# Router logits of a conditioned mixture-of-experts layer: conditioning times (x times router) in place of (conditioning times x) times router

## The chip, the cores and the metric

One core of a Trainium2 chip runs the kernel. Times are device microseconds; a run's time is that of one execution, and the time of a kernel is the median over its runs. Less is better. The profile's engines are PE (TensorE, matmuls), PEld (its weight loads), DVE (VectorE), ACT (ScalarE), POOL (GpSimd) and SP (SyncE).

## The reference

x is 32 x 32 x 256 in float32. Each batch picks a 32 x 32 matrix out of a table of 200 by its index, and the rest is a mixture-of-experts layer with a shared part, on 1024 tokens of 256:

```python
w = weights[conditions]                        # (32, 32, 32)
y = jnp.einsum('bct,bcd->bdt', x, w)           # (32, 32, 256): 1024 tokens of 256
probs = softmax(y @ w_router)                  # 16 experts
top_w, top_i = top_k(probs, 4)                 # top_w normalised to sum 1
g = silu(y @ we1[e]) * (y @ we3[e]) * cw       # 16 experts, hidden size 128
moe_out = sum over e of g @ we2[e]
shared = silu(y @ ws1) * (y @ ws3) @ ws2       # hidden size 512
out = x + shared / 5 + moe_out * 4 / 5
```

## The kernel before

**Layout.** x lies in `acc`, 128 partitions (4 batches x 32 channels) by 8 tiles by 256. The gathered 32 x 32 matrices are put on the diagonals of eight 128 x 128 blocks, `cond_bd`: GpSimd gathers them (L417), SyncE writes them out (L349), and four DMAs bring them back as blocks (`block_in`, two on SyncE's and two on ScalarE's queue). A matmul of a tile's x with its block gives y.

**Start.** TensorE runs `WARM` matmuls of 512 columns on zeros until the blocks are in. Then it makes y's columns (`y_ps`, the features in partitions, two halves of tokens h by two halves of features k), which ScalarE copies to `y_hi` (rounded to the format of fast float32 matmuls) and VectorE completes with `y_lo`, the rest. The logits come from `y_hi` and `y_lo` times a router split the same way (`wr_pair`), 32 matmuls at L854; VectorE adds the two parts (L634), takes the top four by maxima and indices (L636, L640) and makes `mask`, the chosen experts.

**Routing.** TensorE then makes the token rows of y (`token_rows`, four pairs of tiles, L861), which ScalarE copies to `y_row` and writes to `y_of` in HBM. `ranks` (L871, L874) counts the tokens ahead of each token at its experts; VectorE makes the slots (`slot_i`), the one-hot rows `row_hot` (32 instructions, L700) and `tile_hot`; ScalarE makes `dest_hot` out of it. `choices` (32 matmuls, L883) inverts the permutation, which gives `token_i` and `back_i`; GpSimd's 32 gathers of token rows (L444) wait for `token_i`. VectorE's `item_bounds` and `item_rows` make the table of (expert, tile) items, which TensorE spreads (L889).

**Shared part.** `gate_up(s, m)` is six matmuls of 512 columns (step s, m = 0 gate and 1 up), `down(s)` the product behind it; `shared_silu` on ScalarE and `gated` on VectorE stand between them. Of eight steps four are done among the routing and four at the end. `high(n)` on ScalarE and `low(n)` on VectorE split the weights n.

**Expert loop.** Pairs of items, 24 in all: transposes of the gathered rows (`turn_pair`, L950), gate and up products, SiLU, transposes, down products, a merge on VectorE (L791); scatters to `result` (L451) and the combination of the four results of each token follow.

Every engine runs its own instructions in the order in which they are written, and waits are on semaphores that other engines raise. So the order in each engine's block is the schedule. The PSUM banks are shared by name: `row_ps` is `down_ps[0]`, `gate_ps[1]` and `up_ps[1]`; `y_ps` is `gate_ps` and `up_ps`; `rank_ps` and `dest_ps` lie in `down_ps[1][1]`.

## Time and profile before

| | us |
|---|---|
| median of 3 runs | 171.56 |
| lowest, highest | 169.83, 173.35 |
| the profiled execution's own time | 168.37 |
| its span in the profile | 166.4 |

The span is what the profile covers, from the first to the last instruction; the execution's own time has 2 us more around it. The times at the rows are counted from the span's start, and all are of this one execution. Its mean granted TensorE clock was 0.969 of full speed.

### The profile page before, as it was taken

The page shows a single profiled execution, that of the slowest core. Times are in us where ns is not written, and L with a number is a line of the kernel's source. Part 1 is how long each engine was busy: PE and PEld are TensorE (multiplying, and loading weights), DVE is VectorE, ACT ScalarE, POOL GpSimd, SP SyncE. Part 2 cuts the span into 40 slices and gives each one's busy share as a digit, 9 for nine tenths or more (in the row PEclk, how much of TensorE's full clock was granted, in tenths as well). Part 3 has the DMA queues.
Part 4 walks back from the last instruction along what each step waited for, and adds up shares of the span by engine and source line. Part 5 has one row for each costly group of instructions (what it writes and reads, how often), then busy time and mean ns, then how long its engine had stood idle before and what let it go on. Part 6 is the DMA issues. An engine that isn't in the chain of part 4 may idle for free.

```text
span 166.4 us, 2807 instructions
## 1 busy us (share of the span) xinstructions
PE 141.2 (85%) x816; PEld 118.0 (71%) x816; DVE 102.0 (61%) x271; ACT 67.5 (41%) x158; POOL 66.3 (40%) x79
## 2 busy tenths in 40 slices
PE   6979999898849789979897798987799989997840
PEld 2439988686738478959786697976799868885730
DVE  1305769988269965656858759672657464116993
ACT  3006258995425243251632353372533222159200
POOL 0600000007747764745546626644556667200000
PEclk9999879999999999999999999999789999999995
DMA  2626889999354555766655443434341212299433
GB/s 63 224 63 160 274 267 332 267 279 320 112 142 142 176 166 157 214 189 192 202 179 167 158 182 133 161 133 152 128 160 72 119 63 99 83 383 418 197 116 126
DMA packets 23741, 29.81 MB, mean 179 GB/s; under 512 B 4112, under 2 KB 20496, under 8 KB 23600
## 3 DMA queue, kind: packets, MB, share of 16 engines
q1 hardware_dynamic: 19632, 19.86, 35.9%
q0 software_dynamic: 3120, 8.52, 15.8%
q10 hardware_dynamic: 976, 1.26, 2.4%
q8 instruction: 7, 0.11, 0.3%
q14 instruction: 6, 0.05, 0.1%
HBM read 17.58 MB, written 6.42 MB: 144 GB/s over the span
## 4 chain that ended last, share of the span: by engine, by line
PE 44%; DVE 12%; another core or an unknown queue 10%; DMA 10%; ACT 9%; issue 8%; POOL 3%; DVEq 1%; POOLq 1%; ACTq 0%; SPq 0%
PE up_ps L997 12%; PE down_ps L1013 8%; PE down_ps L912 5%; PE gate_ps L950 4%; POOL result L451 3%; PE down_ps L975 2%; DMA raw<-result 2%; PE down_ps L854 2%; DVE acc L809 2%; DMA itok_rows<-in_itok_B 2%; PE down_ps L861 2%; ACT sil L554 2%; ACT raw L566 2%; DMA g<-in_L_cond_weights,cond_idx 2%
## 5 line engine op out<-in xcount | busy, mean ns | idle before, releaser
L444 POOL DMA_INDIRECT store_t<-y_of,token_i x32 | 32.3, 1009 | 49.6 <-DVE token_i L709 29.8
L451 POOL DMA_INDIRECT result<-store_t,back_i x32 | 31.1, 972 | 22.4 <-DVE store_t L791 14.0
L1013 PE MATMUL down_ps<-w,gt 128*128 x94 | 25.2, 389 | 7.8 <-ACT gt L546 7.8
L791 DVE SCALAR_TENSOR_TENSOR store_t<-down_ps,valid,store_t 128x256 f32 x47 | 21.5, 457 | 9.4 <-DVE store_t L791 3.4
L997 PE MATMUL up_ps<-w_hi,x_hi 128*128 x78 | 24.4, 312 | 2.8 <-DVE x_lo L757 1.6
L1013 PEld LDWEIGHTS down_ps<-w,gt 128*128 128x128 f32 x94 | 16.1, 189 | 11.6 <-issue 10.3
L997 PE MATMUL up_ps<-w_hi,x_lo 128*128 x78 | 22.4, 287 | 0.0
L997 PE MATMUL up_ps<-w_lo,x_hi 128*128 x78 | 22.3, 286 | 0.0
L554 ACT ACTIVATE sil<-up_ps 128x256 f32<-128x256 f32 (+1 forms) x24 | 9.2, 383 | 31.9 <-remote 15.6
L762 DVE TENSOR_TENSOR g<-sil,up_ps 128x256 f32<-128x256 f32 (+1 forms) x24 | 9.9, 410 | 17.5 <-ACT sil L554 12.0
L997 PEld LDWEIGHTS up_ps<-w_hi,x_hi 128*128 128x128 f32 x78 | 15.3, 196 | 4.0 <-issue 3.7
L546 ACT ACTIVATE gt<-down_ps 128x256 f32<-128x256 f32 (+1 forms) x24 | 9.1, 378 | 21.3 <-PE down_ps L975 13.8
L997 PEld LDWEIGHTS up_ps<-w_hi,x_lo 128*128 128x128 f32 x78 | 15.4, 197 | 0.0
L997 PEld LDWEIGHTS up_ps<-w_lo,x_hi 128*128 128x128 f32 x78 | 15.2, 195 | 0.0
L757 DVE TENSOR_TENSOR x_lo<-gate_ps,x_hi 128x512 fp32r<-128x512 f32 (+1 forms) x20 | 13.4, 670 | 2.2 <-ACT x_hi L550 1.7
L950 PE MATMUL gate_ps<-ident,xt 128*128 128x128 f32 x94 | 14.6, 278 | 0.0
L950 PEld LDWEIGHTS gate_ps<-ident,xt 128*128 128x128 f32 x94 | 12.0, 143 | 2.4
L625 DVE TENSOR_TENSOR g<-sil,up_ps 128x512 f32<-128x512 f32 x8 | 5.5, 683 | 11.3 <-PE up_ps L899 6.6
L550 ACT ACTIVATE x_hi<-gate_ps 128x512 fp32r<-128x512 f32 (+1 forms) x20 | 11.7, 584 | 0.0
L610 DVE TENSOR_TENSOR w_lo<-raw,w_hi 128x512 fp32r<-128x512 f32 x17 | 11.1, 692 | 0.0
L836 PE MATMUL down_ps<-sil 128*128 128x512 f32 x16 | 9.3, 745 | 1.5 <-DVE sil L580 1.5
L912 PE MATMUL down_ps<-w,g 128*128 128x256 f32 x32 | 7.7, 388 | 3.4 <-issue 2.8
(153 smaller groups left out, 243.5 us busy)
## 6 DMA issues: line engine op xcount, KB each, us to landing
xt<-store_t SPq DMA_DIRECT2D x43, 128.0 KB
raw<-in_L_ffn_we SPq DMA_DIRECT2D x30, 128.0 KB, 3.4
w<-in_L_ffn_we SPq DMA_DIRECT2D x4, 512.0 KB
raw<-result SPq DMA_DIRECT2D x4, 512.0 KB, 4.9
w_lo<-result SPq DMA_DIRECT2D x4, 512.0 KB, 8.1
acc<-in_x SPq DMA_DIRECT2D x2, 512.0 KB, 5.0
y_of<-store_t ACTq DMA_DIRECT2D x1, 1024.0 KB, 5.8
out<-acc SPq DMA_DIRECT2D x3, 256.0 KB, 2.1
```

The lines of the kernel that those rows point to most:

```text
L444: pool.indirect_dma_start(xs[:, j, :], None, y_of, bass.IndirectOffsetOnAxis(ap=token_i[:, j:j + 1], axis=0),).then_inc(tile_in[j % TT], 16)
L451: pool.indirect_dma_start(result, bass.IndirectOffsetOnAxis(ap=back_i[:, j:j + 1], axis=0), merged[:, j, :], None,).then_inc(result_out[j ...
L550: act.activation((x_hi[:, b, :, :] if n >= PLAIN else x_f[b])[:, 0:m, :], xt_ps[b][:, 0:m, :], ACT.Copy).then_inc(t_x_hi, 1)
L554: act.activation(t_sil[:, b, 0:m, :], gu_ps[b][:, 0:m, 0:H], ACT.Silu).then_inc(t_silu, 1)
L610: dve.tensor_tensor(low_of(n), raw_at[n], high_of(n).bitcast(F32), ALU.subtract).then_inc(dve_lo, 1)
L757: dve.tensor_tensor(x_lo[:, b, 0:m, :], xt_ps[b][:, 0:m, :], x_hi[:, b, 0:m, :].bitcast(F32), ALU.subtract).then_inc(t_x_lo, 1)
L762: dve.tensor_tensor(t_gated[:, b, 0:m, :], t_sil[:, b, 0:m, :], gu_ps[b][:, 0:m, H:2 * H], ALU.mult).then_inc(t_g, 1)
L791: dve.scalar_tensor_tensor(out=into, in0=out_ps[n % 2][:, h, :], scalar=valid[:, it:it + 1], in1=into, op0=ALU.mult, op1=ALU.add).then_inc ...
L912: last = pe.matmul(down_ps[h][j][:, i * D:(i + 1) * D], g[:, h, c:c + P], w2_shared(s // 2), start=(s in (0, 1, STEPS, STEPS + 1) and i == ...
L950: last = pe.transpose(xt_ps[b][:, h, k * P:(k + 1) * P], xt[:, r, h, k * P:(k + 1) * P], ident[:, :])
L997: last = pe.matmul(gu_ps[b][:, h, :], (x_hi, x_lo)[a][:, b, h, k * P:(k + 1) * P], pair_of(w, experts[h], k), start=(m == 0), stop=(m == 3 ...
L1013: last = pe.matmul(out_ps[b][:, h, :], gt[:, b, h, :], w2_of(experts[2 + h]), start=True, stop=True)
```

## The change

The logits y times router are made as conditioning times (x times router). While the conditioning is on its way, TensorE transposes x (16 transposes into `y_ps`), ScalarE and VectorE copy that to `x_t`, and TensorE multiplies it by the router in float32 (16 matmuls of 16 columns); VectorE copies the 64 columns of each half to `xw`. With the blocks there, 8 matmuls of `cond_bd` and `xw` give the logits, and VectorE reads them in PSUM. The split router and the reduction go, and the warm-up matmuls are four instead of eight. GpSimd makes the identity ahead of the gather of the conditioning.

The order changes with it. On TensorE: logits, y's columns of half 0, two pairs of token rows, ranks, the other two pairs, a wait for ScalarE's four copies of rows, y's columns of half 1, then the shared steps; the choices stand behind `gate_up(2, 1)` instead of ahead of it. On VectorE `y_low(0)` stands behind the mask, `low(0)` behind the slots, `y_low(1)` behind `tile_hot`, `low(1)` behind the first eight `row_hot`, and `gated(0)` behind sixteen of them instead of eight. On ScalarE the row copies and the split of y are interleaved, with the split of half 1 behind the write of `y_of`.

```diff
--- before.py
+++ after.py
@@ -43,7 +43,7 @@
     RING = 3
     LAG = 3
     SRING = 4
-    WARM = 8
+    WARM = 4
     DIAG_ROUND = 17
     PLAIN = 4
     LATE = 3
@@ -95,7 +95,6 @@
         y_lo = sb("y_lo", [P, KD, T], F32R)
         store_t = sb("store_t", [P, E + TILES, D])
         wr = sb("wr", [P, KD, E])
-        wr_pair = sb("wr_pair", [P, KD, 2, E], F32R)
         ident = sb("ident", [P, P])
         raw = sb("raw", [P, E - LATE, WC])
         xt = sb("xt", [P, RING, 2, D])
@@ -145,11 +144,12 @@
 
         y_row = xs[:, 0:TT, :]
         cond_bd = early(8, 4).rearrange("p (t c) -> p t c", c=P)
+        x_t = early(16, 8).rearrange("p (k t) -> p k t", k=KD)
         row_hot = early(16, 8).bitcast(BF16).rearrange("p (n r) -> p n r", r=P)
         tile_hot = early(24, 2).bitcast(BF16).rearrange("p (n j) -> p n j", j=TILES)
         dest_hot = early(26, 6).bitcast(BF16).rearrange("p (n m j) -> p n m j", m=3, j=TILES)
         small = early(13, 3)
-        lg = small[:, 0:TT * E].rearrange("p (t e) -> p t e", e=E)
+        xw = small[:, 0:TT * E].rearrange("p (t e) -> p t e", e=E)
         top_v = small[:, 128:128 + 8 * TT].rearrange("p (t k) -> p t k", k=8)
         top_i = small[:, 192:192 + 8 * TT].bitcast(U32).rearrange("p (t k) -> p t k", k=8)
         slot_te = small[:, 256:256 + TT * E].rearrange("p (t e) -> p t e", e=E)
@@ -189,7 +189,7 @@
         down_ps = [[ctx.enter_context(nc.psum_tensor(f"down_ps{h}{j}", [P, HALF], F32)) for j in range(2)]
                    for h in range(2)]
         y_ps = [[gate_ps[h], up_ps[h]] for h in range(2)]
-        lg_ps = [down_ps[1][h][:, 0:TH * 2 * E] for h in range(2)]
+        xw_ps, lg_ps = ([b[:, 0:TH * E].rearrange("p (t e) -> p t e", e=E) for b in banks] for banks in down_ps)
         rank_ps = down_ps[1][1]
         dest_ps = down_ps[1][1][:, 0:3 * TILES].rearrange("p (m j) -> p m j", m=3)
         item_ps = down_ps[1][1][:, 3 * TILES:3 * TILES + 4 * ITEMS_UP].rearrange("p (m n) -> p m n", m=4)
@@ -216,8 +216,12 @@
         cond_done = sem("cond_done")
         y_hi_done = sem("y_hi_done")
         y_lo_done = sem("y_lo_done")
-        wr_hi_done = sem("wr_hi_done")
-        wr_lo_done = sem("wr_lo_done")
+        ident_done = sem("ident_done")
+        x_turned = sem("x_turned")
+        x_t_act = sem("x_t_act")
+        x_t_dve = sem("x_t_dve")
+        xw_done = sem("xw_done")
+        xw_kept = sem("xw_kept")
         lg_done = sem("lg_done")
         row_done = sem("row_done")
         row_out = sem("row_out")
@@ -413,6 +417,10 @@
         @block.gpsimd
         def _(pool):
             pool.iota(part_i[:, :], pattern=[[0, 1]], base=0, channel_multiplier=1).then_inc(part_done, 1)
+            pool.memset(ident[:, :], 1.0).then_inc(ident_done, 1)
+            pool.wait_ge(ident_done, 1)
+            pool.affine_select(out=ident[:, :], in_=ident[:, :], compare_op=ALU.is_equal, fill=0.0, base=0,
+                               pattern=[[-1, P]], channel_multiplier=1).then_inc(ident_done, 1)
             pool.wait_ge(idx_done, 1)
             pool.indirect_dma_start(
                 cond_g, None, cond_rows, bass.IndirectOffsetOnAxis(ap=cond_idx[:, 0:1], axis=0),
@@ -420,14 +428,11 @@
 
             pool.iota(count_i[:, :], pattern=[[1, TILES]], base=0, channel_multiplier=0).then_inc(const_done, 1)
             pool.iota(count_w, pattern=[[1, P]], base=0, channel_multiplier=0).then_inc(const_done, 1)
-            pool.memset(ident[:, :], 1.0).then_inc(const_done, 1)
             pool.memset(tri[:, :], 1.0).then_inc(const_done, 1)
             pool.memset(ones[:, :], 1.0).then_inc(const_done, 1)
             pool.memset(ones_f[:, :], 1.0).then_inc(const_done, 1)
             pool.memset(ones_e[:, :], 1.0).then_inc(const_done, 1)
-            pool.wait_ge(const_done, 7)
-            pool.affine_select(out=ident[:, :], in_=ident[:, :], compare_op=ALU.is_equal, fill=0.0, base=0,
-                               pattern=[[-1, P]], channel_multiplier=1).then_inc(const_done, 1)
+            pool.wait_ge(const_done, 6)
             pool.affine_select(out=tri[:, :], in_=tri[:, :], compare_op=ALU.is_gt, fill=0.0, base=0,
                                pattern=[[1, P]], channel_multiplier=-1).then_inc(const_done, 1)
 
@@ -458,8 +463,9 @@
             act.dma_start(wr[:, :, :], w_router.rearrange("(p k) e -> p k e", k=KD)).then_inc(wr_in, 16)
             act.wait_ge(counted, 1)
             act.activation(early_exp[:, 1:2], early_exp[:, 0:1], ACT.Exp)
-            act.wait_ge(wr_in, 16)
-            act.activation(wr_pair[:, :, 0, :], wr[:, :, :], ACT.Copy).then_inc(wr_hi_done, 1)
+            for h in range(2):
+                act.wait_ge(x_turned, KD * h + 1)
+                act.activation(x_t[:, 0, h * HALF:(h + 1) * HALF], y_ps[h][0][:, :], ACT.Copy).then_inc(x_t_act, 1)
 
             act.wait_ge(cond_kept, 16)
             act.wait_ge(zeroed, 1)
@@ -478,22 +484,28 @@
                 act.activation(merged[:, 2 * m:2 * m + 2, :], part[:, 0:1].rearrange("p (a b) -> p a b", a=1).to_broadcast((P, 2, D)),
                                ACT.Copy, scale=0.0).then_inc(t_zero, 1)
 
-            for h in range(2):
+            def split_y(h):
                 for k in range(KD):
                     act.wait_ge(cond_done, KD * h + k + 1)
                     act.activation(y_hi[:, k, h * HALF:(h + 1) * HALF], y_ps[h][k][:, :], ACT.Copy).then_inc(y_hi_done, 1)
-            high(0)
-            high(1)
-            for j in range(4):
-                if j == 1:
-                    act.wait_ge(diff_done, 1)
-                    act.activation(top_e[:, :, :], top_d[:, :, :], ACT.Exp).then_inc(exp_done, 1)
+
+            def keep_rows(j):
                 act.wait_ge(row_done, j + 1)
-
                 act.activation(y_row[:, 2 * j:2 * j + 2, :].rearrange("p i (k c) -> p i k c", k=KD),
                                row_ps[j][:, :].rearrange("p (i c k) -> p i k c", i=2, k=KD), ACT.Copy).then_inc(row_out, 1)
+
+            split_y(0)
+            keep_rows(0)
+            act.wait_ge(diff_done, 1)
+            act.activation(top_e[:, :, :], top_d[:, :, :], ACT.Exp).then_inc(exp_done, 1)
+            keep_rows(1)
+            high(0)
+            keep_rows(2)
+            keep_rows(3)
             act.wait_ge(row_out, 4)
             act.dma_start(y_of.rearrange("(p t) d -> p t d", t=TT), y_row).then_inc(y_kept, 16)
+            split_y(1)
+            high(1)
 
             for n in HI_ROWS:
                 high(n)
@@ -588,8 +600,6 @@
                                      op0=ALU.mult, op1=ALU.add).then_inc(idx_done, 1)
             dve.memset(cond_bd, 0.0).then_inc(zeroed, 1)
             dve.memset(item_e_i[:, :, :], 0).then_inc(zeroed, 1)
-            dve.wait_ge(wr_hi_done, 1)
-            dve.tensor_tensor(wr_pair[:, :, 1, :], wr[:, :, :], wr_pair[:, :, 0, :].bitcast(F32), ALU.subtract).then_inc(wr_lo_done, 1)
 
             done = [0]
 
@@ -601,15 +611,23 @@
                 step(ins)
                 dve.wait_ge(route, done[0])
 
-            dve.wait_ge(const_done, 9)
+            for h in range(2):
+                dve.wait_ge(x_turned, KD * h + 2)
+                dve.tensor_copy(x_t[:, 1, h * HALF:(h + 1) * HALF], y_ps[h][1][:, :]).then_inc(x_t_dve, 1)
+            dve.wait_ge(const_done, 7)
+            dve.wait_ge(ident_done, 2)
             step(dve.tensor_copy(count_r[:, :], count_w))
             step(dve.tensor_copy(sums[:, 0, :], ones_e[:, :]))
+            for h in range(2):
+                r = slice(TH * h, TH * h + TH)
+                dve.wait_ge(xw_done, h + 1)
+                dve.tensor_copy(xw[:, r, :], xw_ps[h]).then_inc(xw_kept, 1)
 
             def low(n):
                 dve.wait_ge(act_hi, turn[n] + 1)
                 dve.tensor_tensor(low_of(n), raw_at[n], high_of(n).bitcast(F32), ALU.subtract).then_inc(dve_lo, 1)
 
-            for h in range(2):
+            def y_low(h):
                 for k in range(KD):
                     dve.wait_ge(y_hi_done, KD * h + k + 1)
                     r = slice(h * HALF, (h + 1) * HALF)
@@ -624,20 +642,14 @@
                     dve.wait_ge(down_done, 3 if s == 3 else s - 1)
                 dve.tensor_tensor(g[:, h, :], sil[:, h, :], up_ps[h][:, :], ALU.mult).then_inc(g_done, 1)
 
-            low(0)
-
-
             for h in range(2):
-                lg_v = lg_ps[h].rearrange("p (t m e) -> p t e m", e=E, m=2)
-                r = slice(TH * h, TH * h + TH)
                 dve.wait_ge(lg_done, h + 1)
-                chain(dve.tensor_reduce(lg[:, r, :], lg_v, AX.X, ALU.add))
                 for t in range(TH * h, TH * h + TH):
-                    step(dve.max(top_v[:, t, :], lg[:, t, :]))
+                    step(dve.max(top_v[:, t, :], lg_ps[h][:, t % TH, :]))
             dve.wait_ge(route, done[0])
             dve.tensor_tensor(top_d[:, :, :], top_v[:, :, 0:TOP_K], top_v[:, :, 0:1].to_broadcast((P, TT, TOP_K)), ALU.subtract).then_inc(diff_done, 1)
             for t in range(TT):
-                step(dve.max_index(top_i[:, t, :], top_v[:, t, :], lg[:, t, :]))
+                step(dve.max_index(top_i[:, t, :], top_v[:, t, :], lg_ps[t // TH][:, t % TH, :]))
             dve.wait_ge(route, done[0])
             chain(dve.tensor_tensor(pick[:, :, :, :], count_i[:, 0:E].bitcast(U32).rearrange("p (a b e) -> p a b e", a=1, b=1).to_broadcast((P, TT, TOP_K, E)),
                                     top_i[:, :, 0:TOP_K].rearrange("p t (k a) -> p t k a", a=1).to_broadcast((P, TT, TOP_K, E)), ALU.is_equal))
@@ -645,8 +657,7 @@
                 chain(dve.tensor_tensor(picks[:, :, :, :], pick[:, :, 0:2, :], pick[:, :, 2:4, :], ALU.add))
                 dve.tensor_tensor(mask[:, :, :], picks[:, :, 0, :], picks[:, :, 1, :], ALU.add).then_inc(mask_done, 1)
 
-            low(1)
-
+            y_low(0)
 
             dve.wait_ge(rank_done, 1)
             rank_v = rank_ps[:, 0:(TT + 1) * E].rearrange("p (t e) -> p t e", e=E)
@@ -660,6 +671,8 @@
             with nc.allow_low_precision(reason="whole numbers"):
                 dve.tensor_reduce(slot_i[:, :, :], picked[:, :, :, :], AX.X, ALU.add).then_inc(slot_done, 1)
 
+            low(0)
+
             dve.wait_ge(slot_done, 1)
             slots = slot_i[:, :, :].rearrange("p t k -> p (t k)")
             step(dve.tensor_scalar(row_i[:, :], slots, P - 1, None, ALU.bitwise_and))
@@ -699,9 +712,12 @@
                 for n in range(TT * c, TT * c + TT):
                     dve.tensor_scalar(row_hot[:, n, :], count_r[:, :], row_f[:, n:n + 1], None, ALU.is_equal).then_inc(row_hot_done, 1)
 
+            y_low(1)
             rows_hot(0)
+            low(1)
+            rows_hot(1)
             gated(0)
-            for c in range(1, TOP_K):
+            for c in range(2, TOP_K):
                 rows_hot(c)
             gated(1)
             dve.wait_ge(inverted, 1)
@@ -834,39 +850,52 @@
             pe.wait_ge(warm_ready, 1)
             for i in range(WARM):
                 pe.matmul(row_ps[0][:, :], warm[:, 0:P], warm, start=True, stop=True)
-            pe.wait_ge(cond_in, 16 * Q)
+            def x_cols(t, k):
+                return acc[:, t, :].rearrange("p (c k) -> p k c", k=KD)[:, k, :]
+
+            pe.wait_ge(ident_done, 2)
             for h in range(2):
                 pe.wait_ge(x_in[h], 16)
                 for k in range(KD):
                     for t in range(TH * h, TH * h + TH):
                         c = (t % TH) * P
-                        last = pe.matmul(y_ps[h][k][:, c:c + P], acc[:, t, :].rearrange("p (c k) -> p k c", k=KD)[:, k, :], cond_bd[:, t, :],
-                                         start=True, stop=True)
+                        last = pe.transpose(y_ps[h][k][:, c:c + P], x_cols(t, k), ident[:, :])
+                    last.then_inc(x_turned, 1)
+            pe.wait_ge(wr_in, 16)
+            for h in range(2):
+                pe.wait_ge(x_t_act, h + 1)
+                pe.wait_ge(x_t_dve, h + 1)
+                for t in range(TH * h, TH * h + TH):
+                    for k in range(KD):
+                        last = pe.matmul(xw_ps[h][:, t % TH, :], x_t[:, k, t * P:(t + 1) * P], wr[:, k, :], start=(k == 0), stop=(k == KD - 1))
+                last.then_inc(xw_done, 1)
+
+            pe.wait_ge(cond_in, 16 * Q)
+            for h in range(2):
+                pe.wait_ge(xw_kept, h + 1)
+                for t in range(TH * h, TH * h + TH):
+                    last = pe.matmul(lg_ps[h][:, t % TH, :], cond_bd[:, t, :], xw[:, t, :], start=True, stop=True)
+                last.then_inc(lg_done, 1)
+
+            def y_columns(h):
+                for k in range(KD):
+                    for t in range(TH * h, TH * h + TH):
+                        c = (t % TH) * P
+                        last = pe.matmul(y_ps[h][k][:, c:c + P], x_cols(t, k), cond_bd[:, t, :], start=True, stop=True)
                     last.then_inc(cond_done, 1)
-
-            pe.wait_ge(wr_hi_done, 1)
-            pe.wait_ge(wr_lo_done, 1)
-            for h in range(2):
-                for k in range(KD):
-                    for m, (y, ready) in enumerate(((y_hi, y_hi_done), (y_lo, y_lo_done))):
-                        pe.wait_ge(ready, KD * h + k + 1)
-                        for t in range(TH * h, TH * h + TH):
-                            last = pe.matmul(lg_ps[h][:, (t % TH) * 2 * E:(t % TH + 1) * 2 * E], y[:, k, t * P:(t + 1) * P],
-                                             wr_pair[:, k, :, :].rearrange("p m e -> p (m e)"),
-                                             start=(k == 0 and m == 0 and t == TH * h), stop=(k == KD - 1 and m == 1), skip_group_check=True)
-                last.then_inc(lg_done, 1)
 
             def token_rows(j):
                 for i in range(2):
                     last = pe.matmul(row_ps[j][:, i * D:(i + 1) * D], cond_bd[:, 2 * j + i, :], acc[:, 2 * j + i, :], start=True, stop=True)
                 last.then_inc(row_done, 1)
 
-            for j in range(4):
-                token_rows(j)
+            y_columns(0)
+            token_rows(0)
+            token_rows(1)
 
             def ranks():
                 pe.wait_ge(mask_done, 1)
-                pe.wait_ge(const_done, 9)
+                pe.wait_ge(const_done, 7)
                 m = mask[:, :, :].rearrange("p t e -> p (t e)")
                 pe.matmul(rank_ps[:, 0:TT * E], tri[:, :], m, start=True, stop=False, skip_group_check=True)
                 for t in range(TT):
@@ -916,18 +945,21 @@
                     last.then_inc(down_done, 1)
 
             ranks()
+            token_rows(2)
+            token_rows(3)
+            pe.wait_ge(row_out, 4)
+            y_columns(1)
             for s in range(2):
                 pe.wait_ge(dve_lo, 1)
-                if s == 1:
-                    pe.wait_ge(row_out, 4)
+                pe.wait_ge(y_lo_done, KD * (s + 1))
                 gate_up(s, 0)
                 gate_up(s, 1)
             pe.wait_ge(w_2_in, 16)
             down(0)
             pe.wait_ge(dve_lo, 2)
             gate_up(2, 0)
+            gate_up(2, 1)
             choices()
-            gate_up(2, 1)
             gate_up(3, 0)
             gate_up(3, 1)
             item_rows()
```

## Rows read from the trace of the kernel before

**Rows 1.** The page's head.

```profile
span 166.4 us, 2807 instructions
```

**Rows 2.** The chain that ended last, 11 to 45 us: start us, us, what.

```profile
9.64 2.08 DMA store_t<-cond_of
...
12.97 0.94 PE up_ps L843 x8
...
15.80 3.48 PE down_ps L854 x32
19.28 3.20 PE down_ps L861 x8
...
23.65 0.86 PE up_ps L861 x4
...
24.57 0.29 PE down_ps L874 x8
...
31.08 1.97 PE down_ps L912 x8
33.05 1.39 PE gate_ps L899 x6
34.44 1.38 PE down_ps L883 x32
...
41.14 3.65 PE down_ps L912 x16
```

**Rows 3.** Timeline of the warm-up: start us, us, engine, line, operation.

```profile
5.94 0.19 PEld L836 LDWEIGHTS down_ps<-sil 128*128 128x128 f32 x1 [0.50 <-issue]
6.37 0.19 PEld L836 LDWEIGHTS down_ps<-sil 128*128 128x128 f32 x1 [0.24 <-issue]
...
9.80 0.19 PEld L836 LDWEIGHTS down_ps<-sil 128*128 128x128 f32 x1 [0.24 <-issue]
...
1.52 9.30 PE L836 MATMUL down_ps<-sil 128*128 128x512 f32 x16 [1.52 <-DVE sil L580]
```

**Rows 4.** A window of 1 us: engines, PEclk, DMA share, GB/s.

```profile
7.00:8.00 1.00, 1.00 (x3) 0.38 (x2) 0.31 (x2) 0.00 (x0) 0.32 (x2) 1.00 0.00 0
```

**Rows 5.** Windows again, for the granted clock, third number from the end.

```profile
15.50:19.10 3.60, 3.60 (x35) 3.60 (x33) 2.59 (x8) 1.75 (x3) 0.00 (x0) 1.00 0.80 242
...
19.60:19.80 0.20, 0.20 (x2) 0.11 (x2) 0.17 (x3) 0.00 (x0) 0.00 (x0) 0.50 0.88 302
...
23.00:23.20 0.20, 0.20 (x2) 0.17 (x2) 0.20 (x1) 0.12 (x1) 0.00 (x0) 1.00 1.05 323
```

**Rows 6.** Timeline of TensorE at the first logits.

```profile
15.56 0.60 PE L854 MATMUL down_ps<-wr_pair,y_hi 128*128 128x32 f32 x4
```

**Rows 7.** The chain in the expert loop: transposes at full and half clock.

```profile
113.46 0.44 PE gate_ps L950 x4
...
118.64 0.82 PE gate_ps L950 x4
```

**Rows 8.** Timeline of VectorE around the routing.

```profile
17.07 0.68 DVE L610 TENSOR_TENSOR w_lo<-xt,w_hi 128x512 fp32r<-128x512 f32 x1
...
19.32 0.29 DVE L634 TENSOR_REDUCE store_t<-down_ps 128x64 f32<-128x128 f32 x1 [0.92 <-PE down_ps L854]
...
22.52 0.22 DVE L646 TENSOR_TENSOR mask<-sil 128x128 bf16<-128x128 bf16 x1
...
28.95 1.40 DVE L700 TENSOR_SCALAR store_t<-store_t 128x128 bf16<-128x128 bf16 x8
```

**Rows 9.** Timeline of ScalarE: a row copy, and the load of SiLU's table.

```profile
20.81 0.60 ACT L493 ACTIVATE store_t<-down_ps 128x512 f32<-128x512 f32 x1 [2.81 <-PE down_ps L861]
...
27.28 1.28 ACT L507 ACT_TABLE_LOAD   x1
```

**Rows 10.** Timeline: GpSimd's first gather, and VectorE's last gated step of the routing.

```profile
37.08 1.01 POOL L444 DMA_INDIRECT store_t<-y_of,token_i  x1 [29.76 <-DVE token_i L709]
...
47.32 0.69 DVE L625 TENSOR_TENSOR g<-sil,up_ps 128x512 f32<-128x512 f32 x1 [4.65 <-remote]
```

## The prediction

> **What bounds the kernel now.** I read the page's head first [rows 1], then the chain of waits from the conditioning's arrival to the first transposes of the expert loop [rows 2]. The reader is to see one chain there, and almost all of it is TensorE: the conditioning blocks land (11.7 us), then come y's columns, the logits, the token rows, the ranks (24.5), two shared steps, the first down product, one gate product, the choices (ended 35.8), and after a VectorE chain and the item table's matmul the down products (from 41.1 on), with the loop over expert pairs at 44.8. The gathers start right behind the choices: GpSimd's first stands at 37.1 [rows 10]. The chain names no DMA between the blocks and 44.8, so weights aren't waited for. All behind 44.8 is untouched by the diff. So the question is by how much the end of the choices moves; item table, down products and loop follow it at a fixed distance.
>
> **TensorE's clock in this stretch.** The granted clock is full while y's columns and the logits run, falls to half (1.2 GHz) at 19.6 and is back at 2.4 GHz at 23.0 [rows 5]. Before the fall TensorE did 32-column matmuls from 15.56 on [rows 6], 4.0 us earlier; before the rise it did 256-column token rows from 19.1 on, 3.8 us earlier. In the loop, four transposes took 0.44 us at full clock and 0.82 at half [rows 7], so work bound by weight loads also pays: 0.11 us and 0.205 us a record. The warm-up begins at half too: its first seven of sixteen records take until 6.8, the rest 0.43 us each [rows 3].
>
> **The change part by part, ahead of the conditioning.**
> - Four warm-up matmuls instead of eight, two records each: the eighth load is at 6.37; the sixteenth is at 9.80 and its matmul's end at 10.8, 1.0 us behind it [rows 3], so the eighth ends at 7.4. Loads are 0.43 us apart and a matmul follows the one ahead a little before that one's end, so I let the next work begin at 7.2.
> - Sixteen transposes of x. x is in: the DMA share is 0 in 7 to 8 us [rows 4]. 16 x 0.11 = 1.75, to 8.95.
> - Four copies of 128x512 out of PSUM, two on ScalarE (0.60, as in rows 9) and two on VectorE (the nearest row is the subtraction of this size, 0.68 [rows 8]). The first half's are done by 8.9 and the second's by 9.9, under TensorE's work. ScalarE's new waits stand ahead of its two conditioning DMAs: its copies end at 9.3, and the blocks' way starts at 9.6 at the latest [rows 2]. A shift of some 0.1 us is hidden, since TensorE comes to the blocks only at 12.5; were x later than 7.2, these DMAs, and the weight loads that SyncE queues behind the blocks, would be later by as much.
> - x times router: sixteen float32 matmuls of 16 columns, two records each as for y's columns. The nearest row is the logits' 32 records in 3.48 [rows 2], 0.11 each; it could be the 0.118 of y's columns (8 records in 0.94). I take the first, the same 128x128 weight load with narrow moving data: 32 x 0.11 = 3.5, to 12.5. So the arrival of the blocks at 11.7 no longer sets anything; that loses 0.8 us.
> - ident on GpSimd ahead of the indirect gather: two short instructions where it waits for the index anyway: nothing. wr_pair's two go, on engines that wait there. The router load is waited for by TensorE alone, at 8.95.
>
> **From the blocks to the ranks.** The new logits are 8 matmuls, 16 records, 1.8 us, against 3.5. Their result goes to VectorE's maxima straight from PSUM, without the reduction [rows 8]. From the logits' end (19.28) to the mask's (22.74) are 3.46 us, less the reduction's 0.31: 3.15; reading PSUM may add up to 0.1 to each of 16 small instructions, bound 0 to 1.6 us, and I take 0 since TensorE is later. TensorE does y's first half (16 records, 1.88 at full clock) and two pairs of token rows (8 records, 1.72 by the up_ps row [rows 2]) before the ranks.
>
> **From the ranks to the choices.** This stretch gets longer, 11.3 us (24.5 to 35.8) before. Counted from the ranks' start: ranks 0.35; the other four token rows 1.72; the new wait for row_out, one ScalarE copy, 0.60 [rows 9], with all of TensorE's y and shared work queued behind it; y's second half 1.88 (4.6 now); four gate and up products of 1.4 [rows 2] (10.2). The down product waits for gated(0), which on VectorE now stands behind y_low(1), two rows_hot of 8 (1.35 each) and low(1): slot_i is there at 2.75, low(0) and tile_hot's chain bring 5.1, y_low(1) waits for ScalarE's last y_hi and ends at 6.5, and the rest with gated(0) ends at 10.6. silu(0) behind four high copies and a table load of 1.28 [rows 9] is there at 9.6. So down starts at 10.75, ends at 12.7 (1.97 [rows 2]); gate_up(2, 0) and, new ahead of the choices, gate_up(2, 1) take 2.8; the choices 1.4: 16.9 us. The row_hot work ends at 13.3 and isn't last. The stretch costs 5.6 us more than before. Behind the choices TensorE has 1.4 us less to do, but the item table waits for VectorE's chain (35.8 to 41.1 with its matmul), so that gives nothing back.
>
> **The sum by clock.** At full clock throughout: logits 12.5 to 14.3, y 16.2, rows 17.9 (mask 17.5), choices' end 34.8; VectorE's y_low(0), now between mask and ranks, can add 0.6 through gated(0). Against 35.8 that is a gain of 0.4 to 1.0, I take 0.5. But the stretch of narrow work now lasts from 8.95 to 14.3, longer than the 4.0 us after which the clock fell in the trace. I let it fall at 12.95: 4 records of the logits are done, 12 take 0.205 each, to 15.4; y's 16 records take twice 0.1175, to 19.2; the wide work has then lasted 3.8 us and the clock is back; token rows to 20.9; choices' end 37.8. That is +2.0 us, with both clock losses counted: 3.0 us in the new kernel, while the old one's loss on the token rows (5.2 us from 19.28 to 24.5, against 16 records x 0.215 = 3.4; 1.8) is already in its 24.5. The trace's execution took 168.37 us (span 166.4): 168.4 + 2.0 = 170.4. The median of the runs is 171.56, so on that scale 173.6, 1.2% more. The runs spread from 169.8 to 173.4, and a difference of some 2% is what such a measurement can tell.
>
> **Transposes and the clock.** In the trace's loop the transposes stand among matmuls of 256 columns and the clock holds, so no row shows what transposes alone do. The Trainium skill ("TensorE: Matmul & The Clock Gate", Part 4: PE-mode transpose) says that the full clock doesn't engage for transposes, since they don't count as TensorE's activity in the same way. This trace neither bears it out nor speaks against it.
>
> **The rivals.**
> - B, the narrow stretch begins with the transposes. From 7.2 the same 4.0 us end at 11.2: 20 records of x times router are done, 12 take 0.205 (13.7), the logits 3.3 (16.9), y 3.8 (20.7), rows 1.7: choices' end 39.3, +3.5, 175.1. If the clock never rises properly on four warm-ups and falls right behind the transposes, nearly all 32 + 16 + 16 records are at half: +5.5, 177. For it: less wide work (7.2 instead of 10.8 us) and more narrow. By the rule of the Trainium skill's page named above it would be this one. Chance 0.22.
> - C, the other side: the clock holds. Then -0.5, 171.1. The point from which it decides: each us at half costs half a us, so below 1 us at half the new kernel is not slower. For it: the x work is followed by the conditioning matmuls at once, where TensorE idled before from 10.8 [rows 3] to 11.7. Against: the one fall in this stretch came on just such narrow work. Chance 0.2.
> - D, routing earlier and a stall gone. VectorE waits 4.65 us before gated(3) at 47.3 [rows 10], of which 2.5 lie behind the end of the down products at 44.8, and the profile names no releaser. If this hangs on what happens to be in flight, it may go with another order: C and 2.5 more, 168.6. Chance 0.1.
> - The change as I sum it, +2.0: chance 0.42. The rest, 0.06, is an order that goes wrong elsewhere, on either side.
>
> **How the numbers follow.** Forecast 173.6. The range takes in D's upper part and B's worse form: 168.8 to 178. Slower by over 2% (175.0) is most of B, a part of the forecast's case where the clock falls earlier by the phase of a run: 0.31. Faster by over 2% (168.1) is D at its best and the unknown: 0.1. Within: 0.59.
>
> **What the profile after would show.** Transposes at 7.2 and x times router's last record by 12.5; the granted clock at 0.5 from about 13 to 19; logits' end at 15.4; ranks at 21 instead of 24.5, yet the choices' end at 37.8 and the first gather at 39. I am wrong if the clock holds (then C), if TensorE idles ahead of the choices for VectorE's row_hot, or if the loop's start doesn't follow the choices at 9.0 us.

## The result, and the profile after

Ten runs each on one chip: 173.5 us median after (171.63 to 175.72), 170.86 before (167.75 to 173.35). The ratio is 1.0195, with a 95% interval of 1.0109 to 1.028: the change costs about 2%. Ratios leave disturbed runs out, so they need not equal the quotient of the medians. The profiled execution of after took 173.56 us; its page begins with the span, 5.4 us longer than before's [rows 1]:

```profile
span 171.8 us, 2862 instructions
```

The chain that ended last, kernel after (start us, us, what). It answers to [rows 2]; L852 is the warm-up, L862 x's transposes, L870 x times router, L877 the logits, L884 y's columns, L889 the token rows, L903 the ranks, L928 the shared gate and up products, L941 the down products, L912 the choices, L918 the item table.

```profile
1.52 5.77 PE down_ps L852 x8
7.29 0.46 PE gate_ps L862 x4
...
9.20 3.77 PE down_ps L870 x32
12.96 3.41 PE down_ps L877 x16
16.37 1.89 PE gate_ps L884 x8
18.27 1.49 PE up_ps L884 x8
19.76 1.73 PE down_ps L889 x8
...
21.54 0.27 PE down_ps L903 x8
...
23.68 0.61 ACT store_t L494
...
32.06 1.88 PE down_ps L941 x8
...
36.73 1.39 PE down_ps L912 x32
...
44.91 5.92 another core or an unknown queue
...
50.95 0.70 DVE g L643
```

The ranks start 3.0 us earlier than before (21.54 against 24.57), and the choices end 2.3 us later: 38.12 against 35.82. Sixteen records of logits took 3.41 us, as long as 32 did before. The reason is in the windows (engines' busy time, then the granted clock, third number from the end), which answer to [rows 5]:

```profile
11.00:12.00 1.00, 1.00 (x11) 1.00 (x11) 0.22 (x1) 0.00 (x0) 0.00 (x0) 1.00 0.30 46
12.00:13.00 1.00, 1.00 (x9) 1.00 (x9) 0.00 (x1) 0.00 (x0) 0.00 (x0) 0.78 0.00 0
13.00:18.00 5.00, 5.00 (x24) 5.00 (x25) 2.20 (x24) 0.00 (x0) 0.00 (x0) 0.50 0.78 209
...
19.00:20.00 1.00, 1.00 (x7) 0.97 (x7) 0.94 (x3) 0.21 (x1) 0.00 (x0) 0.81 0.74 227
```

A mean of 0.78 over 12 to 13 us puts the fall at 12.6, and 0.81 over 19 to 20 the return at 19.4. In between TensorE is never idle, at 1.2 GHz instead of 2.4: it has 16-column work to 16.4, then y's columns, in records of 128.

Further down, the timelines of GpSimd, TensorE and VectorE (start us, us, engine, line, operation, idle time before it):

```profile
39.37 0.96 POOL L449 DMA_INDIRECT store_t<-y_of,token_i  x1 [32.32 <-DVE token_i L725]
...
42.78 0.59 PE L918 MATMUL down_ps<-store_t 48*128 48x192 f32 x2 [1.81 <-DVE store_t L708]
43.30 5.38 PE L941 MATMUL down_ps<-w,g 128*128 128x256 f32 x16
48.51 0.60 PE L982 MATMUL gate_ps<-ident,xt 128*128 128x128 f32 x4
...
50.95 0.69 DVE L643 TENSOR_TENSOR g<-sil,up_ps 128x512 f32<-128x512 f32 x1 [6.04 <-remote]
```

The first gather keeps its distance: 37.08 before [rows 10], 39.37 now, 2.3 us later. The item table's matmul is 2.2 us later (40.55 before). But the down products take 5.4 us instead of 3.7: TensorE was idle for 1.8 us ahead of the item table, and the clock fell again (to half from 43.3 to 46.7). The transposes that open the loop come 3.9 us later than before (48.51 against 44.62), and the last gated step 3.6 (47.32 before). The same places in the kernel before:

```profile
40.55 0.59 PE L889 MATMUL down_ps<-store_t 48*128 48x192 f32 x2 [0.48 <-issue]
41.07 3.72 PE L912 MATMUL down_ps<-w,g 128*128 128x256 f32 x16
44.62 0.60 PE L950 MATMUL gate_ps<-ident,xt 128*128 128x128 f32 x4
```

Two questions follow: is it the clock, and does this second fall cost anything?

### The profile page after: what moved, and what is told of

Same layout as the page of the kernel before. It is cut to its first block, busy times and chain, and to the rows that moved or that the text cites. A ratio compares the mean times of both kernels' runs of the same rounds, so it can differ in the third digit from the quotient of the medians.

```text
span 171.8 us, 2862 instructions
## 1 busy us (share of the span) xinstructions
PE 145.6 (85%) x840; PEld 124.4 (72%) x840; DVE 102.7 (60%) x272; ACT 68.6 (40%) x159; POOL 66.7 (39%) x79
## 4 chain that ended last, share of the span: by engine, by line
PE 61%; DVE 14%; another core or an unknown queue 9%; ACT 7%; issue 6%; DVEq 1%
PE up_ps L1029 13%; PE down_ps L1045 9%; PE gate_ps L928 5%; PE gate_ps L982 4%; PE up_ps L928 4%; PE up_ps L1023 4%; PE down_ps L852 3%; PE down_ps L941 3%; PE down_ps L1007 3%; PE down_ps L870 2%; PE down_ps L877 2%; DVE acc L825 2%; PE gate_ps L884 2%; ACT raw L578 2%
## 5 line engine op out<-in xcount | busy, mean ns | idle before, releaser
L1045 PE MATMUL down_ps<-w,gt 128*128 x94 | 26.3, 402 | 9.4 <-ACT gt L558 7.4
L1045 PEld LDWEIGHTS down_ps<-w,gt 128*128 128x128 f32 x94 | 16.7, 195 | 12.9 <-issue 11.4
L558 ACT ACTIVATE gt<-down_ps 128x256 f32<-128x256 f32 (+1 forms) x24 | 9.1, 378 | 22.4 <-PE down_ps L1007 12.6
L941 PE MATMUL down_ps<-w,g 128*128 128x256 f32 x32 | 9.3, 449 | 2.6 <-DVE g L643 2.6
L941 PEld LDWEIGHTS down_ps<-w,g 128*128 128x128 f32 x32 | 7.0, 229 | 4.5 <-DVE g L643 2.8
```

Of the source, the lines that this page charges most:

```text
L941: last = pe.matmul(down_ps[h][j][:, i * D:(i + 1) * D], g[:, h, c:c + P], w2_shared(s // 2), start=(s in (0, 1, STEPS, STEPS + 1) and i == ...
L1045: last = pe.matmul(out_ps[b][:, h, :], gt[:, b, h, :], w2_of(experts[2 + h]), start=True, stop=True)
```

## The experiments

All edits are made to the kernel after, unless said otherwise. Intervals are 95%.

**Choices first (e1_choices_first).** Is it the place of the choices?

```diff
             gate_up(2, 0)
-            gate_up(2, 1)
             choices()
+            gate_up(2, 1)
```

> The changed kernel with the choices ahead of gate_up(2, 1) again. My account (the order costs on TensorE, and the idle time it leaves ahead of the item table costs a clock loss on the down products): the choices end 1.4 us earlier (36.7 instead of 38.1), TensorE's idle ahead of the item table goes from 1.8 us to 0.4 and the down products take 3.7 instead of 5.4 us, so the time falls by about 3 us, to a ratio to the kernel before of about 1.00 to 1.01. Rival, VectorE's row_hot or ScalarE's dest_hot is what the choices would wait for: they end at 38 as now and the time stays (ratio about 1.02). Rival, the end follows the choices and the clock loss is chance of this execution: 1.4 us less, ratio 1.012.

Twelve runs: ratio 1.0091 (1.004 to 1.0143). Its chain:

```profile
35.63 1.38 PE down_ps L912 x32
...
42.06 0.59 PE down_ps L918 x2
42.64 3.65 PE down_ps L941 x16
```

The choices end at 37.01, 1.1 us ahead of after's and still 1.2 behind before's. TensorE waits only 0.8 us ahead of the item table, and the down products are back at 3.65 us. By this ratio alone the place would be half of the loss. But its interval and after's (1.0109 to 1.028) overlap, the medians of all runs (172.33 against 169.85) stand 1.5% apart, and two later kernels with the same place (below) came out at 1.02, so that share isn't settled.

**The idle time filled (e2_fill_idle).** Eight unused matmuls of 512 columns keep TensorE busy ahead of the item table; outputs are as before.

```diff
             gate_up(3, 1)
+            pe.wait_ge(silu_done, 3)
+            for i in range(8):
+                pe.matmul(gate_ps[0][:, :], w13(high_of(0), 0, 0), y_hi[:, 0, 0:HALF], start=True, stop=True)
             item_rows()
```

> The changed kernel with eight more matmuls of 512 columns (results unused, 0.235 us each) in TensorE's idle 1.8 us ahead of the item table. If the idle time is what lets the clock fall at 43.4: the clock stays at 2.4 GHz there, the sixteen records of down products take 3.7 us instead of 5.4 and the time falls by 1.6 us (ratio about 1.01), though the item table's matmul starts up to 0.2 us later. If the clock falls for another reason, or the loop's start waits for the gathered rows anyway: no change or 0.2 us slower (ratio 1.02).

Its chain shows the clock held, and its ratio nothing gained: 1.0193 (1.0135 to 1.0251).

```profile
42.22 1.85 PE gate_ps L967 x8
44.08 0.56 PE down_ps L918 x2
44.64 3.65 PE down_ps L941 x16
```

So the half clock on the down products is real, but giving it back gains nothing that the runs can tell. Something behind them hides it: gated(3) started at 50.77, 2.5 us behind the down products' end.

**Experts' numbers loaded later (e3_load_late).** TensorE loads the first experts' numbers into registers between the down products and the transposes; I suspected that this held the down products' signal back.

```diff
-            experts = load_experts(0)
...
             down(3)
+            experts = load_experts(0)
```

> The changed kernel with TensorE's first load of expert registers behind down(3) instead of ahead of the first transposes. VectorE's gated(3) waits for a semaphore of down(1) and starts 2.3 us behind the end of its matmuls (before: 2.5 us). If that load holds the semaphore back: gated(3) starts within 0.3 us of the matmuls' end and the time falls by about 2 us (ratio about 1.008). If the wait is for a transfer, for gathered rows or for something else: gated(3) stays 2 us behind and the time does not change (ratio 1.02), or is 0.5 us longer by the load now in the loop's way.

Ratio 1.0167 (1.0094 to 1.024): nothing came of it, and the theory fell. The down products ended at 49.95 here against 48.29 in e2_fill_idle, and gated(3) began at the same time, 50.68 against 50.77. Both kernels' choices end within 0.02 us of 39.36, and gated(3) follows them at 11.3 to 11.4 us whatever the down products do. In the kernel before and in the other experiments in which gated(3) waits for that count it is 11.3 to 11.8, but for e11_pads_ahead, which has 12.8 as after has.

**The clock held (e5_fill_more).** The unknown of the whole prediction, tried directly: twelve unused float32 matmuls of 384 columns are set among x times router and the logits; outputs are as before.

```diff
+            def fill(n):
+                for i in range(n):
+                    pe.matmul(down_ps[1][1][:, 128:HALF], warm[:, 0:P], warm[:, 0:HALF - 128], start=True, stop=True)
...
+                    if t % 2 == 0:
+                        fill(2)
...
+                    if t % TH == 1:
+                        fill(2)
```

> The changed kernel with twelve wide matmuls on zeros (384 columns of float32, 0.32 us each at full clock, results unused) spread among x times router and the logits. If narrow work is what lets the clock fall at 12.7: the granted clock stays at full there, x times router and logits keep 0.11 to 0.12 us a record, y's first half 1.9 us, and the choices end 0.8 us later than in the changed kernel (3.8 us of added work against 3.0 saved), at 38.9. If the clock falls regardless: the added work costs 3.8 to 6 us and the choices end at 42 to 44.

One run, 173.68 us, span 171.8. Its windows, with the clock third from the end, and its chain (L855 the fill, L874 x times router, L883 the logits, L892 y's columns):

```profile
12.00:16.00 4.00, 4.00 (x24) 3.09 (x23) 0.23 (x1) 0.00 (x0) 0.00 (x0) 1.00 0.46 121
16.00:20.00 4.00, 4.00 (x25) 3.05 (x23) 0.50 (x5) 0.00 (x0) 0.00 (x0) 1.00 0.86 233
```

```profile
8.71 0.51 PE down_ps L874 x4
9.21 1.39 PE down_ps L855 x4
10.60 0.80 PE down_ps L874 x8
...
17.50 0.45 PE down_ps L883 x4
...
19.33 0.80 PE down_ps L883 x8
...
21.52 0.35 PE down_ps L883 x4
21.87 1.03 PE gate_ps L892 x8
22.90 0.94 PE up_ps L892 x8
...
40.81 1.39 PE down_ps L920 x32
```

The clock never falls. The logits are 0.45 + 0.80 + 0.35 = 1.6 us instead of 3.41, y's half 1.97 instead of 3.38, x times router 0.51 + 3 x 0.80 + 0.35 = 3.26 instead of 3.77: 3.7 us less. I had mis-sized the fill: such a matmul is two records of 0.35 us, so twelve cost 8.3 us, not the 3.8 that I wrote. The sum then closes: 38.12, + 8.3, - 3.7, and 0.5 less for transposes that ended at 8.71 instead of 9.20, make 42.2, and the choices end at 42.20. In the eight profiled executions that have this stretch unfilled (after and the experiments e1, e2, e3, e7, e10, e11 and e12) the clock fell every time, between 11.4 and 14.2. So it is the unbroken narrow work that lets it fall, as far as one filled execution can show it, and at full clock the choices would have ended at 34.4, 1.4 us ahead of before.

This execution shows one thing more. TensorE's idle time ahead of the item table is that of after, and the clock stays up all the same:

```profile
46.86 0.59 PE L926 MATMUL down_ps<-store_t 48*128 48x192 f32 x2 [1.82 <-DVE store_t L708]
47.38 3.72 PE L949 MATMUL down_ps<-w,g 128*128 128x256 f32 x16
```

**Choices first and a smaller fill (e6_first_and_fill).** The order of e1_choices_first with five fills of 256 columns.

```diff
+            def fill():
+                pe.matmul(down_ps[1][1][:, 256:HALF], warm[:, 0:P], warm[:, 0:D], start=True, stop=True)
...
+                    if t % 2 == 0:
+                        fill()
...
+                if h == 1:
+                    fill()
```

> The choices ahead of gate_up(2, 1), and five wide matmuls on zeros (256 columns of float32, 0.43 us each at full clock, results unused) among x times router and the logits. If the clock's fall in the narrow stretch is what costs 3 us, and 2.1 us of wide work are enough to keep it up: full clock from 7 us on, the choices end at about 36.1 instead of 37.0, and the ratio to the kernel before is about 1.004 (1.009 without the fill). If the wide work is too little, the clock falls as before and the ratio goes up to about 1.02. If the clock costs nothing because something else is last ahead of the choices: the time is as without the fill or 2 us more.

A miss: 173.2 us median of six against 169.07. The fall came all the same, only later (0.78 in 14 to 15 us, 0.50 from 15 to 24), so the fill was paid on top (ten records, 3.7 us, part of them at half clock). The choices ended at 41.5, in an execution whose transposes ended 1.0 us later than after's.

**The new logits in the old order (e7_logits_alone).** Both halves of y ahead of the token rows and the ranks, as in the kernel before, and the choices ahead of gate_up(2, 1); x times router, its logits and what they need stay new, and so do two pairs of token rows behind the ranks. The core of the edit, on TensorE (ScalarE's and VectorE's halves of y move with it, and gated(0) stands behind eight row_hot again):

```diff
             y_columns(0)
+            y_columns(1)
...
             ranks()
+            pe.wait_ge(y_lo_done, 2 * KD)
             token_rows(2)
             token_rows(3)
-            pe.wait_ge(row_out, 4)
-            y_columns(1)
```

> The new logits in an order close to the old one: both halves of y's columns and two pairs of token rows ahead of the ranks, no wait for row_out, the choices ahead of gate_up(2, 1), gated(0) behind eight row_hot. If the order costs and the logits themselves, clock loss included, gain little: ranks at 23.7, the choices end at 36.2 (35.8 in the kernel before), ratio 1.003 to 1.006. If the new logits cost by themselves: ratio at or over the 1.009 of the run with the choices first. If the early ranks were worth something: slower than that, 1.015.

Ratio 1.0202 (1.009 to 1.0314), choices' end at 36.95. The order adds little that the profile shows against e1_choices_first (37.01); half clock from 12.2 to 19.0 is there again. Of the three expectations it is the second that came: the new logits cost by themselves, since the interval's lower end is the 1.009 named there. But the choices end only 1.1 us later than before's, and the ratio, taken at its middle, is 3.4 us: most of this kernel's loss would then lie elsewhere.

**Before, with late choices (e8_before_late_choices).** The one move made alone, in the kernel before.

```diff
-            choices()
             gate_up(2, 1)
+            choices()
```

> The kernel before with one part of the change alone: the choices behind gate_up(2, 1). If the end follows the choices: they end at 37.3, 1.4 us later, the item table at 42.0, the last gated step 6.7 us behind it, and the ratio is 1.008. If TensorE's earlier gate_up(2, 1) gives it back in the down products: ratio 1.00.

Ratio 1.0108 (0.999 to 1.0226): a cost is likely, not shown. Its clock didn't fall at 19.6 in this execution, which hid the move's 1.4 us (choices' end 35.86, before 35.82). The medians of all runs are equal (169.0 against 169.07). TensorE idled 1.9 us ahead of the item table, and the down products took 5.34 us: here late choices alone were followed by that second fall.

**Sixteen short memsets early on VectorE (e10_vector_pad).** Does gated(3)'s wait belong to a place in VectorE's stream of instructions?

```diff
+            for i in range(16):
+                dve.memset(pad[:, i:i + 1], 0.0)
```

> The changed kernel with sixteen tiny writes (0.06 us each) in VectorE's idle time ahead of the blocks. In every run so far VectorE stands 4.5 to 6 us between its low(15) and gated(3), whatever TensorE does. If this gap belongs to a place in VectorE's instruction stream: it moves sixteen instructions ahead, into the item table's chain, and low(15) to gated(3) is under 2 us. If it belongs to a wait of gated(3): it stays where it is.

One run, 172.1 us; the gap stayed ahead of gated(3) (4.49 us, 50.65). Not the place.

**Twelve memsets inside the gap (e11_pads_ahead).** Is VectorE stopped there, or does it wait?

```diff
             low(LO_FRONT[0])
+            for i in range(12):
+                dve.memset(pad[:, i:i + 1], 0.0)
             gated(3)
```

> Adds twelve one-column memsets of an unused tile on VectorE, about 0.06 us each, between low(15) and gated(3); nothing else. In nearly all profiles so far gated(3) begins 11.3 to 11.7 us behind the choices' end, and within 0.06 us of the end of GpSimd's eighth gather (48.72 and 48.76 in e1_choices_first, 50.77 and 50.75 in e2_fill_idle). Theory W, the down products' count reaches VectorE late: VectorE itself is free, so the twelve memsets follow low(15) at once and end some 0.7 us behind it, with about 4 us of idle time between them and gated(3), which begins where it did. Rival S, VectorE itself stands still while GpSimd's first eight gathers run: the memsets, or most of them, come only with the eighth gather's end, right ahead of gated(3). Time within 1 us of the changed kernel's in both cases.

VectorE's timeline:

```profile
45.33 0.68 DVE L629 TENSOR_TENSOR w_lo<-xt,w_hi 128x512 fp32r<-128x512 f32 x1
45.96 0.21 DVE L745 MEMSET pad<- 128x1 f32 x12
52.07 0.69 DVE L644 TENSOR_TENSOR g<-sil,up_ps 128x512 f32<-128x512 f32 x1 [5.90 <-remote]
```

The memsets run at once, and the gap stays behind them: VectorE is free, and gated(3) waits for a count. The expectation names a coincidence, and it holds: in nine profiles gated(3) begins within 0.07 us of the end of GpSimd's eighth gather (47.32 and 47.25 before), and in after and here 1.48 us behind it (50.95 and 49.47; 52.07 and 50.59). That gathers hold VectorE up is refuted; whether they hold the count up, no run tries. (One run, 175.61 us; its clock fell at 11.4.)

**A buffer of its own for gated(3), after (e12_first_own_buffer) and before (e13_before_own_buffer).** With a free buffer it needs no count of down products; down(3) reads the same buffer. e12 has the choices' place of e1_choices_first too.

```diff
+        g_3 = gt.rearrange("p b i d -> p (b i d)")
...
-                if s >= 2:
-                    dve.wait_ge(down_done, 3 if s == 3 else s - 1)
-                dve.tensor_tensor(g[:, h, :], sil[:, h, :], up_ps[h][:, :], ALU.mult).then_inc(g_done, 1)
+                if s >= 2 and s != 3:
+                    dve.wait_ge(down_done, s - 1)
+                dve.tensor_tensor(g_3[:, :] if s == 3 else g[:, h, :], sil[:, h, :], up_ps[h][:, :], ALU.mult).then_inc(g_done, 1)
```

> Changed kernel with the choices ahead of gate_up(2, 1), and gated(3) writes into a buffer of its own (the loop's gt, not yet in use), so that it no longer waits for the down products; everything is still computed. Theory W: gated(3) follows low(15) at once, 7.2 us behind the choices' end instead of 11.7, down(3) follows the transposes without TensorE's idle 2.8 us, and the weights' low parts behind gated(3) come 4.5 us earlier; the time falls by up to 2.7 us against the same kernel without the buffer (ratio to before 1.009 then, 0.993 to 1.009 now; if the gathers bound the loop's start, nothing of it is left). Rival S: gated(3) still begins with the end of GpSimd's eighth gather, and the ratio stays 1.009.

> Kernel before with the same buffer for gated(3), nothing else. Theory W: gated(3) at 42.8 instead of 47.3 us, down(3) at 45.2 instead of 48.1, ratio 0.984 to 1.0. Rival S: gated(3) stays at the eighth gather's end, ratio 1.0.

VectorE's timeline in e13_before_own_buffer, to set beside 47.32 and its 4.65 us of waiting in [rows 10]:

```profile
42.00 0.68 DVE L611 TENSOR_TENSOR w_lo<-xt,w_hi 128x512 fp32r<-128x512 f32 x1
42.60 0.68 DVE L625 TENSOR_TENSOR gt<-sil,up_ps 128x512 f32<-128x512 f32 x1
43.20 4.43 DVE L611 TENSOR_TENSOR w_lo<-raw,w_hi 128x512 fp32r<-128x512 f32 x7
```

And its chain:

```profile
41.14 3.65 PE down_ps L912 x16
44.80 0.44 PE gate_ps L950 x4
45.23 1.73 PE down_ps L912 x8
46.96 1.63 PE gate_ps L950 x4
...
48.67 0.60 ACT sil L551
49.41 2.72 PE up_ps L991 x8
```

The wait is gone, down(3) comes 2.8 us earlier, seven low parts run ahead, and the expert products at L991 still begin only 0.9 us earlier (49.41; 50.33 before). They wait for ScalarE's copy of the first pair's transposes, which starts at 48.67, 3.4 us behind those transposes' modelled end (45.23), in e12_first_own_buffer at 50.73, 3.45 behind 47.28: again a count that TensorE raises. The ratio is 1.0028 (0.9976 to 1.0079): nothing gained. e12 gives 1.0204 (1.0151 to 1.0257), its wait gone as well (gated(3) at 44.64). The stall of 4.5 us that looked like the largest prize here has another wait right behind it.

## Why the prediction was right

**The size and the sign.** Forecast 173.6, range 168.8 to 178; measured 173.5. On the profile's scale I had +2.0 us for the choices' end, which came out at +2.3; as a ratio I had 1.2%, and 1.95% was measured, with 1.09% as the interval's lower end. The direction and the mechanism of the choices' end hold, the size was too small. That the forecast came within 0.1 us is luck: it stood on a median of three runs, 171.56, and over ten runs that median is 170.86, from which +2.0 would have given 172.9; and the profiled spans differ by 5.4 us, not by 2.0.

**Ahead of the conditioning.** Warm-up to 7.29 (I had 7.2), transposes to 9.20 (8.95: 0.12 us a record, not 0.11), x times router to 12.96 (12.5). As I had it, the blocks are no longer waited for.

**The clock.** I let it fall at 12.95 and return at 19.2; it was 12.6 and 19.4. The logits end at 16.37 instead of 15.4: all 16 records were at half, not 12. I put the loss at 3.0 us; e5_fill_more measures 3.7. This is the term that was mis-sized, and it is where the gain went: held at full clock, the change would have been rival C, and better than my sum for it.

**Rival B is as good a description as my forecast.** It put the fall at 11.2 and the choices' end at 39.3. Four profiled executions have TensorE's instructions of after unchanged up to the choices: e2_fill_idle, e3_load_late, e10_vector_pad and e11_pads_ahead. In all four the clock fell between 11.4 and 11.8, and the choices ended at 39.22 to 39.36. After's own, with 38.12, isn't alone either: e1_choices_first and e12_first_own_buffer have the same TensorE instructions up to the first gate product of step 2, and their clock fell at 13.2 and 14.2. In those three, and in e7_logits_alone, it was at half for 6.8 us, in the four others for 10.2. So with this order the choices' end shifts by +2.3 in some executions and by +3.5 in others, and 1.95% of 170.9 is 3.3 us. I gave B 0.22 and the forecast 0.42; the profiles show either about as often as the other. That the clock fell early doesn't show that transposes don't count. The Trainium skill ("TensorE: Matmul & The Clock Gate", Part 4: PE-mode transpose) says that the full clock doesn't engage for transposes. Here it was engaged ahead of them: after's was at 1.00 from 7 to 12 us, through all sixteen, that of the four others at least to 11.4, and no run here had the transposes alone. (The prediction has it that the clock holds in before's loop; it fell there once, to 0.82 us for four transposes [rows 7].)

**From the ranks to the choices.** 16.9 us forecast, 16.6 measured (21.54 to 38.12). I had the down product wait for gated(0) until 10.75 us behind the ranks; it began at 10.5 with no idle time ahead of it, at 32.06, so TensorE's own work set that moment. ScalarE's row copy at 23.68 holds TensorE as I had it, and no rows_hot is waited for.

**What failed: "the loop follows at a fixed distance", 9.0 us.** Read off the timelines, it was 10.4 (38.12 to 48.51), against 8.8 before (35.82 to 44.62). I saw that TensorE would have 1.4 us less to do behind the choices and wrote that this gives nothing back; I didn't ask what the idle time might do to the clock. The down products then took 5.4 us, not 3.7. (With the same idle time e5_fill_more had them at full clock, so the idle time alone doesn't settle it.) The step was wrong, but it doesn't seem to have made the time: e2_fill_idle restored 3.65 and gained nothing. What follows doesn't wait for those products alone. Before's expert products begin 14.5 us behind the choices' end; in e3_load_late, with 5.34 us of down products, it is 14.3, and in after itself 15.8, since gated(3) is late there.

**Rival D.** The stall ahead of gated(3) didn't go with the new order, and e13_before_own_buffer shows that its going would have given nothing. What makes that count late, 2.4 to 2.5 us behind the modelled end of the down products where they ran at full clock, 0.7 at half in three experiments, but 2.3 at half in after and e11_pads_ahead, stays open.

**What else stays open.** From the choices' end to the span's end it is 130.6 us before, 133.7 in after, and 129.6 to 133.3 in the eleven experiments; e2_fill_idle, with choices 1.2 us later than after's, has the shorter span (170.1). e5_fill_more, with choices 4.1 us later, has the same (171.8). Three us of the profiled difference of 5.4 lie there, and none of the experiments names their place. gated(3) is late by 1.4 in after and in e11_pads_ahead, and both have long ends (133.7 and 133.3); but e7_logits_alone (133.1) and e12_first_own_buffer (132.7) have long ends without that. All four fell to half clock twice, for 3.4 us each, between 49 and 160 us (after at 115.0 and 142.3, before once, at 118.8); so did e1_choices_first and e2_fill_idle, whose ends are short (129.9 and 130.7). So the forecast's premise, that the end follows the choices, is only half borne out. How much of the 2% belongs to the choices' place isn't settled either: 1.0091 with the move undone in e1_choices_first, but 1.0202 and 1.0204 in the two kernels that undid it beside something else, with the choices' end 1.1 and 1.8 us later than before's. No version tried is shown to beat the kernel before.

## What to carry to other kernels

Work moved ahead into idle time isn't free if it is narrow: count how long TensorE then does nothing but narrow matmuls, and price the rest of that stretch and the first wider work behind it at half clock, for more than one possible moment of the fall. Compare with several profiled executions: one alone (38.12, where four others had 39.2 to 39.4) would have flattered the forecast. A stage that starts earlier (the ranks, by 3.0 us) is worth nothing if the next product that others wait for (the choices) has been put behind more work. And before chasing a wait of several us, give its instruction a free buffer once, as a probe: here a wait of 4.65 us covered another that ended almost as late.

## What was not expected of the hardware

- The clock fell while TensorE was busy 100% of the time, with 16-column matmuls, 3.4 us into them in after (9.20 to 12.6) and under 3 us into them in e2_fill_idle (8.81 to 11.8). With matmuls of 384 columns in between it stayed at full in the same place (e5_fill_more); with fewer, of 256, it fell 2 us later (e6_first_and_fill).
- The moment isn't a property of the program: the same instructions saw the fall anywhere from 11.4 to 14.2, with 6.8 us at half in four executions (e7_logits_alone, with the same work up to y, among them) and 10.2 in four others. The kernel before fell at 19.6 in one and not at all at that place in another (e8_before_late_choices, the same up to there).
- A narrow float32 record took 0.10 to 0.11 us at full clock (0.80 over 8 in e5_fill_more, 3.48 over 32 before) and 0.213 at half (3.41 over 16 in after): the loss is whole, though such a record moves only 16 columns.
- 0.8 us of idle time ahead of the item table left the clock at full behind it (e1_choices_first); behind 1.8 to 1.9 us it fell in five executions (after, e3, e8, e10, e11) and held in one (e5_fill_more).
- Counts that TensorE raises were acted on up to 3.45 us behind the modelled end of the work that raises them (ScalarE's copy in e12_first_own_buffer). Why stays open.
